# Expert rows scattered to token order by a row number carried in a 129th column, and first maximum after the moments on VectorE

### What does this kernel compute?

```python
x = x + attn0(norm(x))                  # causal, window 64
x = x + xattn0(norm(x), ctx)
x = x + ffn0(norm(x))                   # inner attention, then the experts:
#   logits = layer_norm(h) @ router; top1, top2 of 16 experts, capacity 512 rows each
#   out[t] = h[t] + g1[t] * y[t, 1] + g2[t] * y[t, 2],  g = 0 where the row is over capacity
x = x + attn1(norm(x))                  # causal, rotary positions
x = x + xattn1(norm(x), ctx, keymask)
x = x + ffn1(x)                         # top 2 of 8 experts, all rows kept
# an expert: gelu(row @ W1 + b1) @ W2 + b2, with 512 hidden channels
```

### Which lines change?

The expert inputs get a 129th column with the row number of the token's choice (1 + 2 x token + choice); a row with number 0 is sent to one of 2048 spare rows. ScalarE writes each normed row twice, once per choice, with its number. In the expert stages VectorE makes the destinations of a tile from that column, and GpSimd scatters the tile's four blocks of 128 results to token order. SyncE loads a sequence's two rows per token with one plain transfer. VectorE no longer computes gather indices, and takes the first row maximum after the moments.

```diff
-TILED, DIFFS, ROUTED = (2, 49), (4, 50), (29, 63)
+SLOTS = 4
+TRASH = 2 * T + 1
+ROWS_OUT = TRASH + SLOTS * 512
+TILED, DIFFS, ROUTED = (2, 38), (4, 39), (21, 42)
...
+    of_token = [y[1:TRASH, :].rearrange("(b p k) d -> b p (k d)", p=128, k=2) for y in eout]
... SyncE
+            def fetch(l, b, p):
+                apart(sp, (mix_done, B * l + b + 1 - len(gathered[l])))
+                sp.dma_start(moved[l][:, p].rearrange("p k d -> p (k d)"),
+                             of_token[l][bass.ds(b, 1)].rearrange("b p w -> (b p) w")).then_inc(gathered[l][p], 16)
...
-                        sp.dma_start(eout[l][bass.ts(a, R), :].rearrange("(r p) d -> p r d", p=128),
-                                     rows_out[:, p, 0:blocks, :]).then_inc(stored[p], 16)
...
+                    b, _ = item(t, par, 0)
+                    if b is not None:
+                        fetch(1, b, par)
+                    b, _ = item(t, par, 3)
+                    if b is not None:
+                        sp.wait_ge(mix_done, b + (B + 1))
+                        sp.dma_start(out[bass.ds(b, 1)].rearrange("b t d -> t (b d)"), x_all[:, b, :]) \
+                            .then_inc(written, 16)
... ScalarE
-                        act.activation(r_x[:, r4, :], rows_of[:, r, :], ACT.Identity, bias=negmr[:, rp, 1:2],
-                                       scale=rstd[:, rp, 1:2]).then_inc(r_x_done, 1)
+                        act.activation(r_x[:, r4, :, D], token_ids[:, r, :], ACT.Copy)
+                        act.activation(r_x[:, r4, :, 0:D], rows_of[:, r, :].unsqueeze(1).to_broadcast([128, 2, D]),
+                                       ACT.Identity, bias=negmr[:, rp, 1:2], scale=rstd[:, rp, 1:2]).then_inc(r_x_done, 1)
... VectorE
-                    if c is not None:
-                        maximum(0)
-                    if mn == 3 and m_ is not None:
-                        fetch(0, m_, mp)
...
                         dve.bn_aggr(moments[:, rp, 1, :], r_stats[:, rp, :]).then_inc(r_aggr_done, 1)
+                    if c is not None:
+                        maximum(0)
...
+                        dve.scalar_tensor_tensor(out=in_trash[:, par, :], in0=tile_rows[:, q, :, D], scalar=0.0,
+                                                 in1=trash[:, par, :], op0=ALU.is_equal, op1=ALU.mult).then_inc(in_trash_done, 1)
+                        after(dve, in_trash_done, base + d + 1)
+                        dve.tensor_tensor(out_row[:, par, :], in_trash[:, par, :], tile_rows[:, q, :, D], ALU.add) \
+                            .then_inc(out_row_done, 1)
... GpSimd
-            def gather(l, b, p):
-                apart(pool, (mix_done, B * l + b + 1 - len(gathered[l])),
-                      (index_done, B * l + b + 1))
-                for k in range(2):
-                    pool.indirect_dma_start(
-                        out=moved[l][:, p, k, :], out_offset=None, in_=eout[l],
-                        in_offset=bass.IndirectOffsetOnAxis(ap=index[l][:, p, k:k + 1].bitcast(U32), axis=0)) \
-                        .then_inc(gathered[l][p], 16)
+                def body(t, par):
+                    a, p = item(t, par, 0, m["tiles"])
+                    apart(pool, (out_row_done, base + a + 1),
+                          (rows_out_done, base + a + 1))
+                    for r in range(m["R"] // 128):
+                        pool.indirect_dma_start(
+                            out=eout[l], out_offset=bass.IndirectOffsetOnAxis(ap=out_row[:, par, r:r + 1].bitcast(U32), axis=0),
+                            in_=rows_out[:, p, r, :], in_offset=None).then_inc(stored[p], 16)
```

More of the change, by code:

```diff
@@ L76 @@
 ROWS_IN = [MOE[0]["E"] * REGION[0], MOE[1]["E"] * REGION[1] + MOE[1]["R"]]
-ROWS_OUT = [MOE[0]["E"] * MOE[0]["cap"], MOE[1]["tiles"] * MOE[1]["R"]]
-TILED, DIFFS, ROUTED = (2, 49), (4, 50), (29, 63)
+SLOTS = 4
+TRASH = 2 * T + 1
+ROWS_OUT = TRASH + SLOTS * 512
+TILED, DIFFS, ROUTED = (2, 38), (4, 39), (21, 42)
 N_ZERO = 2 * B
@@ L87, in build @@
           ident_in, masks_in, row_head_in, upper_head_in, rope_in, iotas_in, carry_in, lower_in, out, stop=99):
-    xin = [nc.dram_tensor(f"expert_in{l}", (ROWS_IN[l], D), F32).ap() for l in range(2)]
-    eout = [nc.dram_tensor(f"expert_out{l}", (ROWS_OUT[l], D), F32).ap() for l in range(2)]
+    xin = [nc.dram_tensor(f"expert_in{l}", (ROWS_IN[l], D + 1), F32).ap() for l in range(2)]
+    eout = [nc.dram_tensor(f"expert_out{l}", (ROWS_OUT, D), F32).ap() for l in range(2)]
+    of_token = [y[1:TRASH, :].rearrange("(b p k) d -> b p (k d)", p=128, k=2) for y in eout]
     packs = [pack0_in, pack1_in]
@@ L160, in build @@
         r_stats = sb("r_stats", [128, 2, 6])
-        r_x = sb("r_x", [128, 4, D])
+        r_x = sb("r_x", [128, 4, 2, D + 1])
+        token_ids = sb("token_ids", [128, B, 2])
+        first_ids = sb("first_ids", [128, 2])
+        trash = sb("trash", [128, SLOTS, 4])
+        in_trash = sb("in_trash", [128, SLOTS, 4])
+        out_row = sb("out_row", [128, SLOTS, 4], I32)
         r_xT = sb("r_xT", [128, 2, S])
@@ L180, in build @@
         second = sb("second", [128, 4, 16])
-        source = sb("source", [128, 2, B], I32)
         weight = sb("weight", [128, 2, B])
-        index = [sb(f"index{l}", [128, (2, 4)[l], 2], I32) for l in range(2)]
         moved = [sb(f"moved{l}", [128, (2, 4)[l], 2, D]) for l in range(2)]
@@ L188, in build @@
         pack2 = sb("pack2", [128, 2, PACK2])
-        tile_rows = sb("tile_rows", [128, 2, 4, D])
-        tile_rows2 = sb("tile_rows2", [128, 2, 4, D])
+        tile_rows = sb("tile_rows", [128, 2, 4, D + 1])
+        tile_rows2 = sb("tile_rows2", [128, 2, 4, D + 1])
         rowsT = sb("rowsT", [128, 2, 512])
@@ L193, in build @@
         rows_out = sb("rows_out", [128, 2, 4, D])
-        const_in, setup_done, zero_in, v_pair_zero, steps_zero, shift_base, ones_in = (sem(n) for n in "const_in setup_done zero_in v_pair_zero steps_zero shift_base ones_in".split())
+        const_in, setup_done, zero_in, rows_zero_in, v_pair_zero, steps_zero, shift_base, ones_in = (sem(n) for n in "const_in setup_done zero_in rows_zero_in v_pair_zero steps_zero shift_base ones_in".split())
         x_in_sem = [sem(f"x_in{c}") for c in range(4)]
@@ L213, in build @@
          r_count_ps, r_place_done, r_carry_done, r_placed_done, r_sum_done, r_dest_done, r_kept,
-         routed_dve, routed_act, index_done, mix_half, mix_done, tile_done, rowsT_ps, rowsT_done,
+         routed_dve, routed_act, first_ids_done, in_trash_done, out_row_done, mix_half, mix_done, tile_done, rowsT_ps, rowsT_done,
          fc1_ps, gelu_done, fc2_ps, rows_out_done, written) = (sem(n) for n in (
@@ L222, in build @@
             "r_count_ps r_place_done r_carry_done r_placed_done r_sum_done r_dest_done r_kept "
-            "routed_dve routed_act index_done mix_half mix_done tile_done rowsT_ps rowsT_done "
+            "routed_dve routed_act first_ids_done in_trash_done out_row_done mix_half mix_done tile_done rowsT_ps rowsT_done "
             "fc1_ps gelu_done fc2_ps rows_out_done written").split())
@@ L233, in steps @@
             lead = max(first, lag + lag % 2)
-            turns = (total - lead) // 2
+            turns = (total - lead) // 4
             for t in range(lead):
-                body(t, t % 2)
+                body(t, t % 4)
             with eng.Fori(0, turns) as i:
[L238 to L241, removed]
+                for u in range(4):
+                    body(i * 4 + (lead + u), (lead + u) % 4)
+            for t in range(lead + 4 * turns, total + lag):
+                body(t, t % 4)
         def item(t, par, lag, total=B):
@@ L299, in start @@
             eng.wait_ge(setup_done, SETUP)
-        N_CONST, SETUP = 12, 22
+        N_CONST, SETUP = 12, 28
         layer_of = {2: 0, 4: 1}
@@ L325, in _, with rows_are_back @@
                 .then_inc(ones_in, 16)
+            def rows_are_back(l):
+                tiles = sum(m["tiles"] for m in MOE[:l + 1])
+                sp.wait_ge(stored[0], 64 * ((tiles + 1) // 2))
+                sp.wait_ge(stored[1], 64 * (tiles // 2))
+            def fetch(l, b, p):
+                apart(sp, (mix_done, B * l + b + 1 - len(gathered[l])))
+                sp.dma_start(moved[l][:, p].rearrange("p k d -> p (k d)"),
+                             of_token[l][bass.ds(b, 1)].rearrange("b p w -> (b p) w")).then_inc(gathered[l][p], 16)
             def attention(segment):
@@ L330, in body @@
                     cn, c, cg, cp = sequence(segment, n_, t, par, ROW_MAX)
+                    mn, m_, mg, mp = sequence(segment, n_, t, par, MIX)
+                    if mn == 3 and m_ is not None:
+                        if isinstance(m_, int) and m_ == 0:
+                            rows_are_back(0)
+                        fetch(0, m_, mp)
                     if e is not None and STAGES[n]["cross"]:
@@ L354, in body @@
                             sp.dma_start(ends[bass.ds(c // 2, 1), cp * (REGION[0] // R - 1)]
```

(86 more changed lines are left out.)

### What does the profiler show before the change?

The page is one execution under the profiler, slowest core; times in us unless marked ns, Lnnn a source line. Parts: engine busy times, 40 slices in busy tenths (PEclk is TensorE's granted clock), DMA queues, the critical chain, the costliest instruction groups (busy, mean ns, idle before and its releaser), DMA issues. The chain is left out here.

```text
span 1707.8 us, 43781 instructions
## 1 busy us (share of the span) xinstructions
PE 1425.5 (83%) x12804; PEld 875.2 (51%) x12804; DVE 967.4 (57%) x2558; ACT 836.4 (49%) x1870; POOL 771.8 (45%) x1410
## 2 busy tenths in 40 slices
PE   3999999999999992799577878889999993999900
PEld 1566655555555552577344445555555552777600
DVE  3666777777788882322355555557888874000132
ACT  1566666666766762444143444445656652544300
POOL 2444344444477876000355555553567664000076
PEclk8999999999999996899788888889999996999955
DMA  3111124433000001465100000000010002555422
GB/s 124 46 44 44 44 74 106 106 106 96 2 18 20 19 20 44 138 183 162 33 15 15 13 13 13 13 12 12 18 29 26 28 24 60 146 146 153 119 74 74
DMA packets 119980, 103.76 MB, mean 61 GB/s; under 512 B 33062, under 2 KB 97990, under 8 KB 119622
## 3 DMA queue, kind: packets, MB, share of 16 engines
q1 hardware_dynamic: 111686, 85.72, 18.0%
q0 software_dynamic: 8192, 16.79, 3.5%
HBM read 55.38 MB, written 46.14 MB: 59 GB/s over the span
## 5 line engine op out<-in xcount | busy, mean ns | idle before, releaser
L850 DVE TENSOR_REDUCE negmax<-rowmax 128x8 bf16<-128x1024 f32 x320 | 391.5, 1224 | 194.3 <-PE rowmax L435 193.0
L669 ACT ACTIVATE probs<-score 128x1024 f32<-128x1024 f32 x320 | 328.8, 1027 | 165.6 <-PE score L435 164.4
L1210 POOL DMA_INDIRECT moved<-expert_out,index x128 | 124.9, 976 | 460.4 <-DMA expert_out<-rows_out 329.9
L435 PE MATMUL out_bank<-probs,v_pair 128*32 128x128 f32 x5120 | 192.3, 296 | 2.3 <-issue 0.2
L435 PE MATMUL rowmax<-k_masked,q_bf 32*128 32x512 bf16 x640 | 126.4, 390 | 76.7 <-POOL k_masked L1273 74.8
L435 PE MATMUL score<-q_rows,kT 32*128 32x512 f32 x1280 | 183.0, 641 | 0.0
L1273 POOL TENSOR_TENSOR k_masked<-kT,quad_head 128x512 bf16<-128x512 f32 x160 | 172.4, 1077 | 23.5 <-ACT kT L750 17.8
L802 ACT ACTIVATE hidden<-score,pack 128x512 f32<-128x512 f32 x156 | 106.4, 687 | 149.2 <-PE score L435 148.6
L1236 POOL TENSOR_SCALAR vareps<-moments 128x1 f32<-128x1 f32 (+1 forms) x174 | 40.5, 233 | 301.2 <-DVE moments L924 247.8
L435 PE MATMUL score<-shift,steps_of 128*128 128x512 bf16 (+1 forms) x768 | 166.8, 347 | 7.8 <-DMA shift<-negmaxT 5.9
L435 PEld LDWEIGHTS out_bank<-probs,v_pair 128*32 128x32 f32 x5120 | 144.8, 117 | 32.1 <-issue 28.0
(11 more groups left out here) (179 smaller groups left out, 2409.7 us busy)
## 6 DMA issues: line engine op xcount, KB each, us to landing
expert_in<-hidden SPq DMA_DIRECT2D x32, 520.0 KB
tile_rows<-expert_in SPq DMA_DIRECT2D x55, 256.0 KB, 3.6
pack<-in_pack SPq DMA_DIRECT2D x39, 320.0 KB, 3.1
shift<-negmaxT SPq DMA_DIRECT2D x640, 1.0 KB
pack<-in_pack SPq DMA_DIRECT2D x39, 258.0 KB, 3.0
expert_out<-rows_out SPq DMA_DIRECT2D x39, 256.0 KB, 3.2
expert_in<-hidden SPq DMA_DIRECT2D x32, 256.0 KB
ctxT<-in_ctx SPq DMA_DIRECT2D x64, 64.0 KB, 3.0
```

Source lines behind the costliest of these rows:

```text
L435: return pe.matmul(dst, lhsT, rhs, start=first, stop=last)
L669: act.activation(probs[:, kp, 2 * PER * pair:2 * PER * pair + 2 * PER, :].rearrange("p h q -> p (h q)"), score[:, 2 * pair:2 * pair + 2, : ...
L850: dve.tensor_reduce(negmax[:, cp, 2 * PER * pair:2 * PER * pair + 2 * PER], rowmax[:].rearrange("p b (h k) -> p (b h) k", k=S), X_AXIS, AL ...
L1210: pool.indirect_dma_start(out=moved[l][:, p, k, :], out_offset=None, in_=eout[l], in_offset=bass.IndirectOffsetOnAxis(ap=index[l][:, p, k: ...
```

### How fast was the old version?

| what | value |
|---|---|
| median of 3 runs | 1708.92 us (1708.33 to 1708.97) |
| profiled execution, its time | 1709.74 us |
| its span | 1707.8 us |
| TensorE matmul busy | 1425.5 us (83%) |
| VectorE busy | 967.4 us (57%) |
| ScalarE busy | 836.4 us (49%) |
| GpSimd busy | 771.8 us (45%) |
| mean granted TensorE clock of full speed | 0.911 |
| L1_attn, 860 to 1100 us: TensorE busy of 240, clock | 191.34 us, 0.83 |
| end, 1630 to 1708 us: TensorE, GpSimd busy of 78 | 0, 54.73 us |

### What did the forecast say?

Most of the kernel was taken as TensorE-bound, but L1_attn and the end as hanging on GpSimd's gathers. Savings of 50 + 40 - 10 + 3 = 83 us gave about 1626 us, range 1598 to 1660.

### Did it help?

Faster: a run takes 5.9% less time than it did.

The changed kernel takes 1608.02 us (median, 1606.38 to 1609.14), against 1708.95 us in the same comparison: a ratio of 0.9408 with a 95% interval of 0.9392 to 0.9425, about 101 us less. The profiled execution took 1609.14 us; its span is 1607.3 us.

What follows compares the result with a forecast made beforehand.

Steps and rivals of the forecast that it cites:

- L1_attn, forecast 50 us less: In L1_attn, no gathers and earlier moments save 43 us over 32 turns, plus 7 us for TensorE's clock.
- The mis-sized term: In L1_attn, GpSimd's rotary product can start some 1.35 us sooner a turn: 43 us over 32 turns.
- a better clock: In L1_attn, a shorter wait may raise TensorE's granted clock from 0.83; 7 us added as an estimate.
- forecast 40 us less for the loads: At the end, plain loads in place of gathers: 32 sequences take 40 us in place of 80.
- 5 us more for the last scatters: At layer 1's expert stage, the last tile's scatters come after its results and cost some 5 us.
- a round trip of 4.6 us over four buffers: At the end, 2.6 us landing plus about 2 us issue and mixing, over four: 1.15 us, taken as 1.25.
- Layer 0's last scatters: At layer 0's expert stage, the last tile's scatters come after its results and cost some 5 us.
- the index arithmetic that goes: Index arithmetic no longer needed gives back a few microseconds, put at 3 us.
- The strongest way to a slower time: Expert stages: 516-byte rows and scattered stores cost over 2.5 us more per tile, about 1725 us; slower given 0.05.

### Why was the prediction right, and where it was small?

The main cause: in L1_attn (the fourth stage, with the first mixing inside it) GpSimd's in-order work stood between the mixing and the masked keys that TensorE waited for, and the change took the gathers off that chain and moved the rest of it ahead. TensorE's wait for the masked keys fell from 64.4 to 3.1 us, and the stage went from 322.8 to 255.9 us. At the end of the kernel, plain loads in place of gathers, less the wait for the last scatters, took another 35.0 us. Together that is 101.9 us; the rest of the span grew by 1.4, which leaves the 100.5 us that the span lost.

- L1_attn, forecast 50 us less, measured 66.9. The mechanism was right: gathers and late moments made GpSimd's rotary product start after its input was there. The chain was shown by undoing halves. With the first row maximum put back ahead of the moments, the changed kernel took 1629.27 us and its L1_attn 274.4 us. With that maximum alone moved in the kernel before, and the gathers kept, it took 1655.40 us and its L1_attn 272.6 us. Either half alone frees about three quarters, since both shorten one wait: 64.4 us for the masked keys before, 41.9 with the scatters and loads alone, 27.0 with the order alone, 3.1 with both. Only with both does the product follow its input: it had to wait for that input in 30 turns, against 6 with either half and 2 before.
- The mis-sized term is the forecast's 1.35 us a turn for the product starting sooner, with 7 us in all for a better clock, or 1.57 us a turn. Measured over the stage it is 66.9 / 32 = 2.1 us. Two turns compared, 10.33 and 7.99 us long, say where the other part lies. Product late against its input: 1.38 us before, 0.08 after, so 1.30, as forecast. From the first row maximum matmul to the product's input: 5.66 before, 5.11 after, with the probability-value matmuls at 1.08 us in place of 1.94. From the product to the next first matmul: 3.29 before, 2.80 after, with the masked keys at 1.04 us in place of 1.50. So 1.30 + 0.55 + 0.49 = 2.34 us. The turn before is one with long masked keys; their median over the stage was 1.28 us, and with that the sum is 2.12, near the 2.1 of the stage. The forecast took the turn's other pieces as fixed.
- The clock. In the kernel before, the granted clock was 0.51 (the lower of its two levels) from 933.56 to 935.50 us, just after TensorE's wait of 1.9 us for the masked keys; in the same matmuls of the changed kernel it was 1.00. Four more matmuls a turn, put into that wait in the kernel before, raised the clock of L1_attn from 0.82 to 0.92 and saved 2.9 us there, so the clock was no cause by itself. In the changed kernel the chain runs through the matmuls that got shorter, and there it can count for more; how much of the 66.9 us it makes was not tried apart. TensorE's busy time in the stage gives a rough bound: it fell from 255.7 to 226.3 us (the latter from the changed kernel with its stores moved, whose trace has nearly all matmuls), so by my estimate the clock's part is not much over 30 us.
- The end, forecast 40 us less for the loads and 5 us more for the last scatters, measured 35.0 us in all. From the first fetch to the end it is 44.8 us in place of 85.3, or 40.5 less, and the last scatters cost 5.5 us. A sequence takes 1.25 us in most turns, as forecast, but that number was partly luck: the forecast had a round trip of 4.6 us over four buffers, 1.15 us, rounded up for the stores. The last load's round trip, from its issue at 1602.29 to the end of its mixing at 1605.34, was 3.05 us, or 0.76 over four, and did not hold the pace. Issue did: a load and a store, 0.62 us each. SyncE was not waiting for data, since its store at 1601.66 came 1.7 us after the mixing that it stores had ended; and with the stores moved from SyncE to ScalarE's queue the end went from 54.2 to 43.4 us.
- Layer 0's last scatters, forecast 5 us, cost 3.4 us: from the last expert result to the first mixing it is 7.8 us before and 11.2 us after. The last result itself came 1.7 us sooner after the first load of a tile, so the stretch grew by 1.6 us only. In layer 1 it came 0.7 us sooner. Together that is near the 3 us forecast for the index arithmetic that goes, but whether the arithmetic is the cause was not tried.
- The strongest way to a slower time, expert tiles that wait for rows of 516 bytes, did not come: layer 1's experts took 178.9 us against 179.6, and the four scatters of a tile, 1.25 us apart, fit under its matmuls.

### What carries over to other kernels?

When an engine that is half idle releases the busiest one, look at what its queue holds ahead of the releasing instruction, and at what that in turn waits for: here one reduction moved down by a few lines was worth 54.7 us by itself. Two cures for one wait do not add, so price them together and not each alone. Where many small transfers are left at the end of a kernel, count the issues on each queue: two a sequence on one engine took 1.25 us, and splitting them over two engines took 10 us off.

### What did the runs show of the hardware?

- An indirect transfer of 128 rows held GpSimd about 0.95 us and the next came 1.25 us after it, for the gathers before and for the scatters of the results alike; a plain transfer held SyncE's queue 0.34 us, and at the end load and store came 0.62 us apart.
- Masked keys on GpSimd and the query rows on VectorE slow each other. Where they overlapped in the turn shown of the kernel before, the query rows started first (940.93 us) and took 0.69 us, and the masked keys (941.02 us) took 1.50; the masked keys' median over the stage was 1.28 us. In the changed kernel, beside VectorE's row maximum, which reads matmul results from PSUM (the memory that matmuls write) and not SBUF, they took 1.04 us. In the changed kernel with the first row maximum put back ahead of the moments, the masked keys started first (940.62 us) and took 1.04, and it was the query rows (940.76 us) that were long, 1.44 us in place of 0.66. The Trainium skill, SBUF — State Buffer, section "SBUF: two separate sides", says that a VectorE operation with two SBUF inputs and a GpSimd operation that reads SBUF lock each other out for a whole instruction, whichever starts first going ahead. The two cases agree: in each the one that started first kept its length.
- With the changed kernel's output stores moved from SyncE's to ScalarE's queue the end took 43.4 us in place of 54.2. The Trainium skill, DMA: Bandwidth & Descriptors, section "Issuing engines are not separate DMA queues", says that issuing from several engines saves only the issuing time, which it calls usually small beside the transfer. This run agrees that issue was what it saved, and here, at 10.8 us of 54.2, that was not small.
